# Attention and channel-mix block: the last two query tiles of the second part in full fp32

## The diff under test

Parts 8 and 9 of the channel mix are no longer split. Their kk, rr and ff products are plain fp32 matmuls, two per output tile (one for each half of the contraction), with kk over 128 columns. The weights for them, `whole_k`, `whole_v` and `whole_r`, are the sums of the stored halves, made by GpSimd with three additions in slots of their own (`UN_AT`) and kept in input buffers of groups already done. The transposes of these parts go to P·V banks and stay there; mix reads them from PSUM. The rounding on ScalarE and the subtractions on GpSimd and VectorE for these parts are gone. The tables have new numbers from slot 61 on, and `END` goes from 559 to 717; slots cost nothing themselves.

```diff
-    HT_AT = [..., (67, 70), (100, 112), (192, 192), (195, 196), (272, 273)]
-    MIX_AT = [..., (70, 71), (121, 121), (194, 194), (201, 203), (279, 279)]
-    KK_AT = [..., (75, 75), (177, 180), (200, 202), (221, 232), (443, 467)]
-    RR_AT = [..., (98, 131), (186, 187), (207,), (321,), (476,)]
-    FF_AT = [..., (106, 125), (191, 191), (386,), (428,), (558,)]
+    HT_AT = [..., (69, 70), (82, 110), (222, 222), (227, 229), (266, 269)]
+    MIX_AT = [..., (70, 70), (125, 125), (224, 227), (231, 233), (323, 334)]
+    KK_AT = [..., (74, 74), (167, 176), (233, 233), (240, 264), (375, 434)]
+    RR_AT = [..., (79, 138), (198, 218), (237,), (321,), (487,)]
+    FF_AT = [..., (92, 142), (221, 221), (337,), (344,), (716,)]
+    UN_AT = [(69,), (76,), (155,)]
...
# PV_AT, its last products: before 193, 193, 193, 194, 194, 194, 195, 203, 203; after 223, 223, 224, 224, 224, 226, 226, 229, 230, 232
...
+            if use[0] == "hT" and use[1] in SINGLE:
+                return o_of(PARTS[use[1]][0], use[2])
...
+        whole_k, whole_v = [x_in[:, (NG - 4) % NX, 2 * i:2 * i + 2, :] for i in range(2)]
+        whole_r = x_in[:, (NG - 3) % NX, 0:2, :]
...
+            def unsplit(n):
+                whole, i, G = ((whole_k, 0, NG - 4), (whole_v, 2, NG - 4), (whole_r, 1, NG - 3))[n]
+                pool.wait_ge(out_ready, 2 * (G + 1))
+                g.tensor_tensor(whole, ffn_hi[:, i].bitcast(f32), ffn_lo[:, i].bitcast(f32), ALU.add).then_inc(whole_ready, 1)
...
# ScalarE
-                a.activation(hT[:, h, r.start + 1:r.stop + 1], bank_of("hT", J, h)[:, r], ACT.Copy)
                 if J in SINGLE:
-                    scaled(h, MU_K, h).then_inc(mu_done, 1)
-                    if h == KC - 1:
-                        for i in range(KC):
-                            scaled(KC + i, MU_R, i).then_inc(mu_r_done, 1)
+                    scaled(J, h, MU_K, h).then_inc(mu_done, 1)
...
             def mix_part(J, j):
+                if J in SINGLE:
+                    if j < KC:
+                        sc.wait_ge(mixed, 2 * KC * J + KC)
+                        scaled(J, KC + j, MU_R, j).then_inc(mu_r_done, 1)
+                    return
...
             def kk_part(J, h):
+                if J in SINGLE:
+                    a.activation(single(J, h), bank_of("kk", J, h)[:, r], ACT.Relu).then_inc(k_relu, 1)
+                    return
...
# VectorE: mix of a single part, first column from hT, the others from the bank
+                    v.scalar_tensor_tensor(mix[:, j, c], hT[:, h, c], cols[:, om, h:h + 1], mix[:, j, c], ALU.mult, ALU.add)
+                    if j >= KC and J < LAST:
+                        v.tensor_copy(hT[:, h, r.stop:r.stop + 1], bank[:, r.stop - 1:r.stop])
+                    c = slice(r.start + 1, r.stop)
+                    v.scalar_tensor_tensor(mix[:, j, c], bank[:, r.start:r.stop - 1], cols[:, om, h:h + 1], mix[:, j, c],
+                                           ALU.mult, ALU.add).then_inc(mixed, 1)
...
-                v.tensor_tensor(single(J, h), act[:, h, r], act[:, h, r], ALU.mult).then_inc(single_squared, 1)
+                v.tensor_tensor(single(J, h), single(J, h), single(J, h), ALU.mult).then_inc(single_squared, 1)
...
# TensorE
+                if J in SINGLE:          # kk
+                    for k in range(KC):
+                        last = mm(bank_of("kk", J, h)[:, r], whole_k[:, k, h * P:(h + 1) * P], mix[:, k, r], start=k == 0, stop=k == KC - 1)
...
+                if J in SINGLE:          # rr
+                    for k in range(KC):
+                        last = mm(bank_of("rr", J, i)[:, 0:C], mix[:, KC + k, span(J)], whole_r[:, k, :], start=k == 0, stop=k == KC - 1)
...
+                if J in SINGLE:          # ff
+                    for k in range(KC):
+                        pe.wait_ge(single_squared, KC * SINGLE.index(J) + k + 1)
+                        last = mm(bank_of("ff", J, i)[:, 0:C], single(J, k), whole_v[:, k, :], start=k == 0, stop=k == KC - 1)
```

More of the change, by code:

```diff
@@ L113, in attention_channel_mix_block @@
     WARM = (0, 1)
-    PV_AT = [6, 10, 11, 12, 18, 18, 22, 22, 22, 23, 24, 24, 26, 26, 26, 27, 27, 28, 28, 29, 30, 30, 31, 31, 41, 41, 42, 42, 42, 43, 43, 43, 44, 44, 44, 44, 44, 44, 45, 47, 49, 53, 55, 55, 57, 57, 58, 60, 61, 61, 62, 63, 68, 68, 69, 69, 71, 71, 71, 72, 72, 74, 74, 74, 96, 132, 134, 158, 186, 188, 188, 188, 189, 189, 189, 189, 192, 192, 193, 193, 193, 194, 194, 194, 195, 203, 203]
-    MT_AT = [(4,), (12,), (23,), (40,), (44,), (53,), (66,), (71,), (135,)]
-    MB_AT = [(5,), (16,), (23,), (40,), (44,), (54,), (67,), (72,), (171,)]
+    PV_AT = [6, 10, 11, 12, 18, 18, 22, 22, 22, 23, 24, 24, 26, 26, 26, 27, 27, 28, 28, 29, 30, 30, 31, 31, 41, 41, 42, 42, 42, 43, 43, 43, 44, 44, 44, 44, 44, 44, 45, 47, 49, 53, 55, 55, 57, 57, 58, 60, 61, 61, 62, 64, 68, 68, 68, 69, 70, 70, 71, 73, 73, 73, 73, 73, 77, 143, 157, 181, 203, 206, 216, 218, 219, 219, 223, 223, 223, 223, 223, 224, 224, 224, 226, 226, 229, 230, 232]
@@ L117, in attention_channel_mix_block @@
+    MT_AT = [(4,), (12,), (23,), (40,), (44,), (53,), (65,), (71,), (126,)]
+    MB_AT = [(5,), (16,), (23,), (40,), (44,), (54,), (67,), (72,), (167,)]
     STATS_AT = {1: (-2, -2), 2: (3, 3), 3: (10, 11), 4: (27, 27), 5: (39, 39), 6: (43, 43), 7: (58, 59)}
-    APPLY_AT = {1: (1, 1), 2: (4, 6), 3: (15, 20), 4: (30, 30), 5: (40, 40), 6: (44, 44), 7: (62, 62)}
+    APPLY_AT = {1: (1, 1), 2: (4, 6), 3: (15, 20), 4: (30, 30), 5: (40, 40), 6: (44, 44), 7: (61, 62)}
     XT_AT = {1: (2, 2), 2: (7, 10), 3: (23, 23), 4: (31, 32), 5: (43, 43), 6: (48, 49), 7: (62, 62)}
-    KT_AT = {1: (4, 6), 2: (12, 13), 3: (27, 31), 4: (36, 36), 5: (44, 44), 6: (50, 52), 7: (65, 69)}
@@ L121, in attention_channel_mix_block @@
[L121 to L125, removed]
@@ L126, in attention_channel_mix_block @@
-    FF_AT = [(25, 25), (33, 34), (41, 41), (56, 56), (68, 68), (106, 125), (191, 191), (386,), (428,), (558,)]
-    END = 559
+    KT_AT = {1: (4, 6), 2: (12, 13), 3: (27, 31), 4: (36, 36), 5: (44, 44), 6: (50, 52), 7: (68, 68)}
+    V_AT = {0: (0, 1), 1: (6, 7), 2: (17, 23), 3: (38, 42), 4: (45, 45), 5: (46, 53), 6: (61, 72), 7: (147, 159)}
+    HT_AT = [(16, 22), (28, 28), (34, 35), (50, 52), (58, 58), (69, 70), (82, 110), (222, 222), (227, 229), (266, 269)]
+    MIX_AT = [(22, 22), (28, 28), (35, 38), (52, 52), (58, 60), (70, 70), (125, 125), (224, 227), (231, 233), (323, 334)]
@@ L128, in attention_channel_mix_block @@
+    KK_AT = [(24, 24), (31, 31), (40, 40), (54, 54), (62, 62), (74, 74), (167, 176), (233, 233), (240, 264), (375, 434)]
+    RR_AT = [(24, 24), (32, 32), (40, 40), (54, 54), (62, 62), (79, 138), (198, 218), (237,), (321,), (487,)]
+    FF_AT = [(25, 25), (33, 34), (41, 41), (56, 56), (63, 67), (92, 142), (221, 221), (337,), (344,), (716,)]
+    END = 717
     FT_AT = [(-3,), (3,), (4,)]
+    UN_AT = [(69,), (76,), (155,)]
     IDLE = (6, 1, 3, 0, 0)
@@ L134, in stages @@
                             ("stats", STATS_AT), ("hT", HT_AT), ("kk", KK_AT), ("rr", RR_AT), ("ff", FF_AT),
-                            ("xT", XT_AT), ("kT", KT_AT), ("v", V_AT), ("fT", FT_AT), ("mb", MB_AT)):
+                            ("xT", XT_AT), ("kT", KT_AT), ("v", V_AT), ("fT", FT_AT), ("un", UN_AT), ("mb", MB_AT)):
             for n, at in (table.items() if isinstance(table, dict) else enumerate(table)):
@@ L182, in attention_channel_mix_block @@
         USES += [("S", s, 0)] if 0 <= s < NS else []
-        USES += [u for u in STAGES[s] if u[0] in ON_PE]
+        USES += [u for u in STAGES[s] if u[0] in ON_PE and (u[0] != "hT" or u[1] not in SINGLE)]
     y_t = y.rearrange("b (n p) c -> p (b n) c", p=P)
@@ L267, in attention_channel_mix_block @@
          h_ready, hT_ready, mu_done, mu_r_done, prev_ready, mixed, mix_high, mix_split, k_ready, k_relu,
-         own_ready, last_mix_split, last_act_split, squared, single_squared, act_high, act_split, r_ready, gate_ready, ff_ready, ff_used, out_ready, last_out_ready) = [sem(n) for n in (
+         own_ready, whole_ready, squared, single_squared, act_high, act_split, r_ready, gate_ready, ff_ready, ff_used, out_ready, last_out_ready) = [sem(n) for n in (
             "wk_loaded wq_loaded wv_loaded wo_loaded bo_loaded bias_loaded col_loaded warm_ready minus_ready q_taken bias_ready ffn_loaded stored const_ready fold_ready first_ready taken_ready fold_moved fold_split "
@@ L274, in attention_channel_mix_block @@
             "h_ready hT_ready mu_done mu_r_done prev_ready mixed mix_high mix_split k_ready k_relu "
-            "own_ready last_mix_split last_act_split squared single_squared act_high act_split r_ready gate_ready ff_ready ff_used out_ready last_out_ready").split()]
+            "own_ready whole_ready squared single_squared act_high act_split r_ready gate_ready ff_ready ff_used out_ready last_out_ready").split()]
         block = ctx.enter_context(nc.Block())
@@ L395, in act_low @@
                 pool.wait_ge(act_high, KC * J + h + 1)
```

(82 more changed lines are left out.)

## What the kernel has to compute

```python
x = x + attention(layernorm(x), Wq, bq, Wk, bk, Wv, bv, Wo, bo)   # one head of 256, causal softmax
x = x + channel_mix(layernorm(x))

def channel_mix(x):
    x_prev = jnp.concatenate([jnp.zeros((B, 1, C), x.dtype), x[:, :-1, :]], axis=1)
    xr = mu_r * x + (1.0 - mu_r) * x_prev
    xk = mu_k * x + (1.0 - mu_k) * x_prev
    r = jax.nn.sigmoid(jnp.einsum('btc,dc->btd', xr, W_r))
    k = jnp.einsum('btc,dc->btd', xk, W_k)
    k_act = jnp.square(jax.nn.relu(k))
    return r * jnp.einsum('btc,dc->btd', k_act, W_v)
```

## Baseline

| what | value |
|---|---|
| time, median of 3 runs | 362.97 us (362.35 to 363.37) |
| the profiled execution's own time | 362.65 us |
| its span | 360.6 us |
| TensorE busy | 351.1 us (97%) |
| VectorE, ScalarE, GpSimd busy | 260.4, 239.6, 219.6 us |
| granted TensorE clock | full in each of 40 slices |
| chain that ended last | 86% TensorE, 6% VectorE, 4% ScalarE |
| GpSimd subtraction that makes a low half, 128x512 | 1159 ns mean |
| last P·V matmul of the kernel starts | 345.79 us |
| transposes of the last tile start | 349.16 us |
| its kk product starts, its ff product starts | 353.50, 356.56 us |
| fp32 matmul of 128 columns (line 945), start to next start | 46.85 to 47.07 us |

### Profiler output for the unedited kernel

The page is one execution under the profiler, slowest core; times in us unless marked ns, Lnnn a source line. Parts: engine busy times, 40 slices in busy tenths (PEclk is TensorE's granted clock), DMA queues, the critical chain, the costliest instruction groups (busy, mean ns, idle before and its releaser), DMA issues.

```text
span 360.6 us, 6804 instructions
## 1 busy us (share of the span) xinstructions
PE 351.1 (97%) x2457; PEld 321.4 (89%) x2457; DVE 260.4 (72%) x571; ACT 239.6 (66%) x468; POOL 219.6 (61%) x258
## 2 busy tenths in 40 slices
PE   8999999999999999999999999999999999999995
PEld 6788888889999798899998889899999999999985
DVE  4698798689666966867718785777776889663655
ACT  2445636787569647678565678587387767899482
POOL 3012531758777655679564357869166967599961
PEclk9999999999999999999999999999999999999999
DMA  7700000000030003004000000210001000000101
GB/s 209 228 2 1 2 0 3 1 2 1 2 116 2 1 2 116 3 0 118 0 3 0 2 0 3 55 63 2 2 0 60 3 0 0 32 31 0 60 0 58
DMA packets 11905, 10.64 MB, mean 30 GB/s; under 512 B 1889, under 2 KB 11874, under 8 KB 11874
## 3 DMA queue, kind: packets, MB, share of 16 engines
q1 hardware_dynamic: 10512, 10.23, 8.9%
q10 hardware_dynamic: 1362, 0.01, 0.2%
HBM read 6.04 MB, written 4.19 MB: 28 GB/s over the span
## 4 chain that ended last, share of the span: by engine, by line
PE 86%; DVE 6%; ACT 4%; issue 2%; POOL 1%; ACTq 0%; DVEq 0%
PE W L821 18%; PE W L824 17%; PE W L825 17%; PE O L1001 8%; PE O L1003 8%; PE O L1002 8%; PE W L857 3%; DVE xhat L620 2%; PE B L972 1%; ACT mix L495 1%; DVE peak L690 1%; DVE h_row L723 1%; PE B L981 1%; ACT st L440 1%; PE O L1026 1%
## 5 line engine op out<-in xcount | busy, mean ns | idle before, releaser
L373 POOL TENSOR_TENSOR p_lo<-st,p_hi 128x512 fp32r<-128x512 f32 (+1 forms) x71 | 81.0, 1159 | 39.1 <-ACT p_hi L440 38.8
L440 ACT ACTIVATE st<-W 128x512 f32<-128x512 f32 (+1 forms) x79 | 42.4, 538 | 47.9 <-PE W L825 45.2
L690 DVE TENSOR_TENSOR peak<-peak,W 128x512 f32<-128x512 f32 (+3 forms) x70 | 42.3, 604 | 43.5 <-ACT st L440 42.9
L1001 PE MATMUL O<-v_hi,p_hi 128*128 128x258 f32 x241 | 69.5, 288 | 0.1
L1003 PE MATMUL O<-v_hi,p_lo 128*128 128x258 f32 x241 | 68.0, 282 | 0.0
L1002 PE MATMUL O<-v_lo,p_hi 128*128 128x256 f32 x241 | 67.7, 281 | 0.0
L824 PE MATMUL W<-xT_lo,kT_hi 128*128 128x512 f32 (+2 forms) x176 | 62.0, 352 | 0.0
L821 PE MATMUL W<-xT_hi,kT_hi 128*128 128x512 f32 (+2 forms) x176 | 61.4, 349 | 0.0
L825 PE MATMUL W<-xT_hi,kT_lo 128*128 128x512 f32 (+2 forms) x176 | 60.0, 341 | 0.0
L391 POOL TENSOR_TENSOR mix_lo<-mix,mix_hi 128x512 fp32r<-128x512 f32 (+2 forms) x36 | 41.2, 1175 | 14.7 <-ACT mix_hi L440 14.7
L440 ACT ACTIVATE p_hi<-st 128x512 fp32r<-128x512 f32 (+1 forms) x71 | 40.4, 569 | 13.3 <-PE O L1003 11.8
(11 more groups left out here) (152 smaller groups left out, 849.2 us busy)
## 6 DMA issues: line engine op xcount, KB each, us to landing
out_dram<-gate SPq DMA_DIRECT2D x15, 256.0 KB, 2.1
x_in<-in_L_attn_y_all_dram SPq DMA_DIRECT2D x7, 512.0 KB, 4.4
x_in<-in_L_attn_y_all_dram SPq DMA_DIRECT2D x2, 256.0 KB, 5.0
h_row<-in_L_attn_Wk_dram SPq DMA_DIRECT2D x1, 256.0 KB, 3.5
h_row<-in_L_attn_Wq_dram SPq DMA_DIRECT2D x1, 256.0 KB, 4.3
st<-in_L_attn_Wv_dram SPq DMA_DIRECT2D x1, 256.0 KB, 5.4
st<-in_L_attn_Wo_dram SPq DMA_DIRECT2D x1, 256.0 KB, 5.8
mix<-in_L_ffn_W_k_dram SPq DMA_DIRECT2D x1, 256.0 KB, 6.7
```

Of the source, the lines that this page charges most:

```text
L373: g.tensor_tensor(lo[:, r], score_tile(u), hi[:, r].bitcast(f32), ALU.subtract).then_inc(p_split, 1)
L440: a.activation(dst, src, ACT.Copy, **kw).then_inc(done, 1)
L690: v.tensor_tensor(peak[:, J % 2, r], peak[:, J % 2, r], scores, ALU.max).then_inc(maxed, 1)
L1001: mm(o[:, 0:VW], hi[:, r], v_hi[:, j + b, :], start=j + b == 0, stop=False)
```

## A guess before measuring

TensorE was taken to bound the kernel. Savings of 0.6 + 0.6 + 0.5 + 0.3 = 2.0 us, less 0.2 us for VectorE, gave a predicted 361.2 us, range 360.0 to 362.8 us.

## Measured

New time over old: 0.9964, so close to no change.

The changed kernel takes 361.43 us (median of 7 runs, 361.06 to 362.31) against 363.01 us before (median of 7, 362.35 to 363.37). The ratio is 0.9964 with a 95% interval from 0.9954 to 0.9974: 0.36% faster, about 1.3 us (the two medians lie 1.58 us apart). Time minus span changes from run to run by about a microsecond (1.8 to 3.0 us, whichever kernel), spans hardly: seven runs of the changed kernel have spans of 359.2 to 359.5 us, the profiled one of before has 360.6.

The account below looks back on a forecast made before the run.

Parts of the forecast that it names:

- Less work for TensorE, 0.6 us: Products of parts 8 and 9: kk 0.56 us less, twice; rr and ff 0.14 us more, four times; net 0.6 us less.
- No wait for the rotating bank, 0.6 us: Behind the last transposes: the product's 0.6 us wait for ScalarE's scaling goes, with the transposes in P·V banks.
- The last ff waits 0.5 us less: Last ff: its 0.7 us wait for VectorE's low half shrinks to relu and square, mostly hidden by rr; 0.5 us back.
- kk of part 7 behind the last P·V product fills 0.3 us: Ahead of the last transposes: the moved kk product should fill 0.3 us of idle TensorE time.
- 0.2 us off for VectorE's small first-column operations and its last square: Subtracted from the saving: these operations, and the square perhaps queueing behind the residual addition, cost 0.2 us.
- New stage positions elsewhere have next to no idle time of TensorE to win back: Stages away from the end: new positions were said to offer almost no idle TensorE time; no size given.
- the gaps behind the last P·V product: End of the kernel: claimed as TensorE's only real gaps, 0.6 us between 349 and 351 us.
- GpSimd's additions, 3.6 us at worst, taken as free: 330 to 340 us: three 1.2 us additions could delay P·V's low halves, giving 364.6 us; held unlikely, slower overall 0.07.

## Looking back

### Why the prediction was right, and where its sum was not

361.2 us was predicted, with a range of 360.0 to 362.8, and 361.43 us was measured. The direction and the time are right, but that the time came out so close is in part luck, as two errors of the sum partly cancel: the end of the kernel gained 2.65 us where 1.8 were forecast, and the stages ahead of it lost 1.25 us where none was.

The main cause of the 1.4 us in the spans is this. Behind the last P·V matmul TensorE stood idle for about 2.3 us before, waiting for the normalized rows, for a bank and for the last rounding; now for about 0.1 us, nearly all of it just ahead of the last ff product. Beside that it has 0.5 us less to do there. Of these 2.65 us, 1.25 us were lost again ahead of the last P·V matmul. This is a net figure: the wait for VectorE's maxima at 304.9 us alone costs 1.29 us from start to start (1.14 us as listed), three new waits for GpSimd's low halves between 326 and 339 us cost 0.3 to 0.4 us each, and waits of before became shorter or went (0.34 us for ScalarE at 343.7 us among them).

- **Less work for TensorE, 0.6 us.** Right. A kk product takes 0.89 us where it took 1.44 (0.88 forecast), rr and ff 0.88 and 0.86 us where they took 0.72 (0.86 forecast): 0.5 us in all. The Trainium skill, "FP8 and Floating Point Precision", TensorE Precision Notes, says that true FP32 takes four passes through the array. The trace comes near that: an fp32 matmul of 256 columns takes 0.43 us, 3.6 times the 0.12 us of an fp32r one.
- **No wait for the rotating bank, 0.6 us.** Right in kind: with the transposes back in rotating banks and copied by ScalarE, everything else as changed, 0.73 us returned between these stages (no row names what ended it) and the last ff product came 0.87 us later. The 0.6 us was misread: the profile gives it as the sum of two waits for ScalarE's scaling, 0.17 us at 343.66 us, ahead of the last P·V matmul, and 0.47 us at the product meant, which cost 0.63 us from start to start.
- **The last ff waits 0.5 us less.** Right in kind, low in size. The four fp32 records of the last ff take 1.08 us in the chain where those of the tile before take 0.86, so 0.2 us of waiting are left, 0.12 us of it ahead of the first; before it was 0.9 us.
- **kk of part 7 behind the last P·V product fills 0.3 us.** The mechanism was right, the size far off. Moved back ahead of the last six P·V matmuls, with nothing else altered, it made the last ff product 1.28 us later (about 1.2 us of it by the move) and took the ratio from 0.9964 to 0.9990. From the last P·V matmul to the normalized rows of the last tile over 3 us pass on VectorE and GpSimd, and the shorter fp32 kk of part 8 no longer fills them. I had counted this saving and the move as two separate gains; the saving of part 8 counts only because of the move. The new code in the old order gained just 0.6 us and waited 1.28 us at that place.
- **0.2 us off for VectorE's small first-column operations and its last square.** It depends on the order. In the old order these operations stand ahead of the last tile's layer norm, and its reciprocal started 0.98 us behind the last P·V matmul where it was 0.32 us; in the changed kernel it is 0.32 us again (345.60 to 345.92 us).
- **Idle time was read too small.** The profile lists a wait from the modelled end of the matmul before it, 0.28 us behind its start, while matmuls follow one another every 0.12 us. The gap listed as 0.73 us cost 0.90 us (the matmul before it starts at 355.54, the next could at 355.66 and did at 356.56), the one listed as 0.47 us cost 0.63 us (from 350.27 the next could start at 350.39 and did at 351.02). With the smaller ones ahead of the transposes and behind them this makes 2.3 us, where I had added up 1.4 us.
- **"New stage positions elsewhere have next to no idle time of TensorE to win back."** This step failed. Nor were the gaps behind the last P·V product the only real ones: the kernel before also waited 0.49 us, as listed, for normalized rows at 341.64 us. A stretch without idle time has nothing to win, but it can lose, and I put no term for it. With the table entries up to slot 78 put back alone, the 1.14 us wait was gone and the last P·V matmul started 0.72 us earlier.
- **GpSimd's additions, 3.6 us at worst, taken as free.** Far from the worst case, but not free. With only the third moved behind the P·V weights, the last P·V matmul started 0.41 us earlier; the time could not be told from that of the changed kernel. Two waits for GpSimd's low halves at 337 and 338 us, 0.26 us each as listed, stayed. They are there with the new order alone and no additions, and also with the new code in the old order, where the last P·V matmul started 0.68 us later than before the change: either half brings them, and the kernel before has neither.

The two runs together recover 1.13 of the 1.25 us lost; a run with both was not made, so that they add up is argued, not shown, and about 0.1 us of each may be a difference between traces.

### What to carry to other kernels

Work saved on the busiest engine counts only where that engine doesn't then wait for another: write down the latency of the chain beside it and the work left to fill it, and move a product into the gap when one gets shorter. A new order of stages is a change with a cost of its own: the same tables were worth 2.6 us of loss with the old arithmetic and about 0.9 us of gain with the new. In a stretch where the busiest engine never waits, ask how many buffers are held when the next engine is away for its longest time.

### What the runs showed of the hardware

VectorE's subtract-and-scale that writes `h_row` takes 0.41 us in most cases and 1.4 us in some. All 32 of the changed kernel, and then the three that start from 301.0 to 301.6 us (minimum, median, maximum ns):

```profile
L735 DVE TENSOR_SCALAR h_row<-x_in,mean_var,per_tile x32: 403/412/1397, 44.5 to 348.3; 128x256 f32<-128x256 f32 x32
...
L735 DVE TENSOR_SCALAR h_row<-x_in,mean_var,per_tile x3: 408/409/1386, 301.0 to 301.6; 128x256 f32<-128x256 f32 x3
```

The two long ones, and GpSimd at the time:

```profile
301.60 2.68 DVE L735 TENSOR_SCALAR h_row<-x_in,mean_var,per_tile 128x256 f32<-128x256 f32 x2
...
301.38 2.75 POOL L404 TENSOR_TENSOR mix_lo<-mix,mix_hi 128x512 fp32r<-128x512 f32 x2
304.09 1.32 POOL L417 TENSOR_TENSOR x_in<-ffn_hi,ffn_lo 128x512 f32<-128x512 f32 x1
```

The two that take 0.41 us are over or under way when GpSimd begins at 301.38 us; the two long ones (1.39 and 1.37 us) fill the time of its two subtractions, about 1.37 us each, and by an estimate the maxima are late by 1.9 us through them (2 x 1.38 less 2 x 0.41). The Trainium skill, "SBUF — State Buffer", Who interferes with whom, says that VectorE in its two-port modes and GpSimd take a shared pair of ports for a whole instruction each and that the other "fully blocks". The trace agrees here: the long ones last as long as one GpSimd instruction. No run moved these subtractions, so the cause is read from the overlap, not shown by an experiment. The same 1.38 us were there in the kernel before (three instructions, 3.00 us); only there two maxima were due behind them, and TensorE found a rotating bank free. Whether the wait at 304.9 us would go if GpSimd's subtractions were placed elsewhere wasn't tried.
